# Full contraction rows for the context projections' fifth term and for the maxima's matmuls

## The chip, the cores and the metric

The kernel runs on the 8 cores of one Trainium2 chip, the same program on each, and no core talks to another. The time is the device time of the slowest core, in microseconds (us). TensorE is called PE, its weight loads PEld, VectorE DVE, ScalarE ACT, GpSimd POOL and SyncE's DMA queue SP.

## The reference, cut to what matters

```python
def _attn(xq, xc, Wq, Wk, Wv, Wo, bo):
    q = (xq @ Wq).reshape(B, N, HEADS, D_HEAD)      # 16 heads of 64
    k = (xc @ Wk).reshape(B, S, HEADS, D_HEAD)
    v = (xc @ Wv).reshape(B, S, HEADS, D_HEAD)
    scores = jnp.einsum('bnhd,bshd->bhns', q, k) * D_HEAD ** -0.5
    attn = jax.nn.softmax(scores, axis=-1)
    out = jnp.einsum('bhns,bshd->bnhd', attn, v).reshape(B, N, HEADS * D_HEAD)
    return out @ Wo + bo

x = _attn(_ln(x, g1, b1), _ln(x, g1, b1), Wq1, Wk1, Wv1, Wo1, bo1) + x   # x: 2048 x 256
x = _attn(_ln(x, g2, b2), context, Wq2, Wk2, Wv2, Wo2, bo2) + x          # context: 1601 x 192
x = _geglu_ff(_ln(x, g3, b3), Wp, bp, Wf, bf) + x
```

All is in float32.

## The kernel before, in words

Each core owns 256 of the 2048 queries and computes keys and values of all tokens itself. The work runs in 16 units: units 0 to 7 are the pairs of heads of layer 0 (self-attention, 2048 keys, 16 tiles of 128), units 8 to 15 those of layer 1 (1601 context keys, 13 tiles). A unit has one slot per tile of keys. In each slot PE makes the scores of both heads (`scores`, L528 and L534), ACT takes the exponential, POOL adds it up for the sums, and every second slot PE multiplies the probabilities of two tiles with the values (`weighted_values`, L548, 64 output columns).

Precision is kept by splitting: a number is its fp32r-rounded high part plus a low part. A key chunk is computed into a PSUM bank by a job `("k", T, j)` for unit T, chunk j of 4 (512 keys in layer 0, 400 or 402 in layer 1). ACT copies the high part (L775, semaphore `hi_ready`), then DVE subtracts and writes the low part (L927, which frees the bank: `taken(job)`). Tile `k_both[T % 2][a]` of head a holds the high part in its own 64 rows and the low part in the other 64. `q_hi[T % 2][a]` holds the high part of the queries in both halves.

The exponential needs an upper estimate of each query's largest score. Jobs `("max", T, j, i)` make it ahead of unit T, from the high parts alone: for chunk j and query tile i a pair of matmuls (L566, one per head a), each over 64 rows, head 0 in rows 0 to 63 and head 1 in rows 64 to 127, into three banks in turn. DVE reduces each (L864, `max_taken`); a job `("row", T)` turns the result into a row that the scores' second matmul uses.

The context has 192 columns. `projection(1)` (L512) gives five terms for the keys and values of layer 1: three over 128 rows, one over all rows of `ctx_rest` (high part of the last 64 columns in rows 0 to 63, low part in rows 64 to 127) with weight part 1, and the fifth over `ctx_rest`'s first 64 rows with weight part 3, the low part of the last 64 weight rows. The host stores these 64 weight rows twice, so that parts 1 and 3 have all 128 rows filled. `work_job` uses the terms at L603 (keys) and L616 (values, two tiles a job, 256 columns each).

The order of the work is written out by hand in `schedule()` and `unit_jobs(u)`. In unit u the jobs for unit T = u + 1 stand in these slots: layer 0: q at 0, k chunks at 1, 3, 5, 7, the eight max jobs at 3 to 10; layer 1: q at 0, k chunks at 0, 2, 3, 5, max jobs at 2 to 9. So a chunk's first pair (i = 0) comes with the next chunk's k job behind it in the same slot, and its second pair (i = 1) a slot later. Value jobs of a quarter stand in slots 9, 11, 13, 15 (layer 0) or 7, 8, 9, 11 (units 10 to 13); those of quarters 4 and 5 fill the boundary between the layers, where also unit 8's maxima stand. Unit 7 makes the four key chunks of unit 8. Before unit 0 steps with one job each build up the keys and values of unit 0.

Every engine goes through STEPS in this order by itself. DVE deviates in one thing: the low parts of k jobs are put in a list `late` and done in the next step that is a unit's slot, or that has maxima, after that step's reductions:

```python
            late = []
            for step in STEPS:
                maxima = [job for job in step.jobs if job[0] == "max"]
                for job in maxima:
                    job_part(job)
                if maxima or step.tile is not None:
                    for job in late:
                        job_part(job)
                    late = []
```

Of the kernel before, what the change touches and what calls it, by code (L numbers as in the profile page):

```python
# [11 lines left out]
P = 128  # L12
HALF = P // 2
# [13 lines left out]
CTX_REST = CTX_DIM - P  # L27
# [36 lines left out]
def layer_of(unit):  # L64
    return unit // PAIRS
# [154 lines left out]
COUNTS = Counts(STEPS)  # L220
# [21 lines left out]
def xattn_block(nc, x, ctx, cols, bias, wqk, wv, wo, wp, wf, out):  # L242
    number, bank_of, uses = COUNTS.number, COUNTS.bank, COUNTS.uses
# [4 lines left out]
    with stack:  # L248
        def sb(name, shape, dtype=FP32, within=stack):
            return within.enter_context(nc.sbuf_tensor(name, shape, dtype))  # L250

        def sem(name):
            return stack.enter_context(nc.semaphore(name))
# [5 lines left out]
        ctx_hi = sb("ctx_hi", [P, CTX_COLS], FP32R)  # L259
        ctx_lo = sb("ctx_lo", [P, CTX_COLS], FP32R)  # L260
        ctx_rest = sb("ctx_rest", [P, CTX_COLS], FP32R)
# [3 lines left out]
        q_hi = [[sb(f"q_hi{b}{a}", [P, QUERIES], FP32R) for a in range(2)] for b in range(2)]  # L265
# [23 lines left out]
        k_both, k_one = [], []  # L289
# [36 lines left out]
        def psum(name):  # L326
            return stack.enter_context(nc.psum_tensor(name, [P, BANK], FP32))

        score_banks = [psum(f"scores{n}") for n in range(2)]
        max_banks = [psum(f"max_scores{n}") for n in range(3)]  # L330
# [45 lines left out]
        hi_ready = sem("hi_ready")  # L376
# [13 lines left out]
        def taken(job):  # L390
            return work_taken[bank_of[job]]
# [7 lines left out]
        def _(sp):  # L399
# [25 lines left out]
            for step in STEPS:  # L425
                for job in step.jobs:
                    if job[0] == "k":
                        _, T, j = job
                        start, width = LAYERS[layer_of(T)].key_chunks[j]
                        sp.wait_ge(hi_ready, COUNTS.split[job] + 1)  # L430
# [34 lines left out]
        def _(pool):  # L465
# [11 lines left out]
            for step in STEPS:  # L477
                for job in step.jobs:
                    if job[0] == "split":
                        _, g, c = job  # L480
                        k = DIM_TILES * g + c

                        pool.wait_ge(xn_hi_ready, k + 1)
                        cut = slice(g * BANK, (g + 1) * BANK)
                        nc.gpsimd.tensor_tensor(xn_lo[:, c, cut], probs[:, k % RING, :],
                                                xn_hi[:, c, cut].bitcast(FP32), ALU.subtract).then_inc(xn_lo_ready, 1)
                if step.tile is None:
                    continue
                u, t = step.tile
                if not 0 < t < added_tiles(u):  # L490
                    continue
                g = tile_number(u, t)
                rows = LAYERS[layer_of(u)].tile_keys[t]
                acc = sums[0:rows, u % 2, :]
                if t == 1 and u >= 2:

                    pool.wait_ge(work_ready, number["sum", u - 2] + 1)
                if t > 1:
                    pool.wait_ge(sums_added, adds_through(u, t - 1))
                pool.wait_ge(probs_ready, g + 1)  # L500
                nc.gpsimd.tensor_tensor(acc, probs[0:rows, (g - 1) % RING, :] if t == 1 else acc,  # L501
                                        probs[0:rows, g % RING, :], ALU.add).then_inc(sums_added, 1)

        @block.tensor
        def _(pe):
            def projection(layer):

                if layer == 0:
                    return ([(c, P, xn_hi[:, c, :]) for c in range(DIM_TILES)]
                            + [(c, P, xn_lo[:, c, :]) for c in range(DIM_TILES)]  # L510
                            + [(2 + c, P, xn_hi[:, c, :]) for c in range(DIM_TILES)])
                return [(0, P, ctx_hi), (0, P, ctx_lo), (2, P, ctx_hi), (1, P, ctx_rest), (3, CTX_REST, ctx_rest)]  # L512

            def scores(u, t):
                g, b = tile_number(u, t), u % 2
# [38 lines left out]
            def max_pair(job):  # L554
                _, T, j, i = job
                start, width = LAYERS[layer_of(T)].max_chunks[j]
                if j == 0 and i == 0:
                    pe.wait_ge(hi_ready, COUNTS.split["q", T] + 1)
                if i == 0:
                    pe.wait_ge(hi_ready, COUNTS.split["k", T, j] + 1)  # L560
                for a in range(2):
                    n = COUNTS.max_number[job] + a
                    if n >= 3:
                        pe.wait_ge(max_taken, n - 2)
                    rows = slice(a * HALF, (a + 1) * HALF)
                    nc.tensor.matmul(max_banks[n % 3][:, 0:width], q_hi[T % 2][a][rows, i * P:(i + 1) * P],  # L566
                                     k_both[T % 2][a][rows, start:start + width],
                                     start=True, stop=True).then_inc(max_ready, 1)

            def work_job(job, unit_tiles):  # L570
# [20 lines left out]
                elif kind == "k":  # L591
# [6 lines left out]
                    if T == PAIRS and j == 0:  # L598
                        for k in range(2 * CTX_GROUPS):
                            pe.wait_ge(taken(("ctx", k)), uses["ctx", k])  # L600
                    terms = projection(layer_of(T))
                    for n, (part, rows, src) in enumerate(terms):
                        last = nc.tensor.matmul(work[:, 0:width], w_k[0:rows, part, :], src[0:rows, start:start + width],  # L603
                                                start=(n == 0), stop=(n == len(terms) - 1))
                elif kind == "v":
# [4 lines left out]
                    if Q == 0:  # L610
                        pe.wait_ge(xn_lo_ready, 2 * (n // 2) + 2)
                    terms = projection(layer)
                    for t in range(2 * n, min(2 * n + 2, LAYERS[layer].steps)):
                        m = LAYERS[layer].tile_keys[t]
# [51 lines left out]
            for step in STEPS:  # L666
                if step.tile is not None:
                    scores(*step.tile)
                    tiles += 1
                for job in step.jobs:  # L670
                    if job[0] == "max":
                        max_pair(job)
                    elif job[0] in WORK:
                        work_job(job, tiles)

                if len(behind) == 2 or step.copy_out is not None:
                    for tile in behind:
                        weighted_values(*tile)
                    behind = []
                if step.tile is not None:  # L680
                    behind.append(step.tile)
# [20 lines left out]
            for f in range(FF_TILES):  # L702
                if f >= 2:
                    pe.wait_ge(hidden_done, f - 1)
                for dst, col, done in ((ff_banks[2 * (f % 2)], FF + f * P, gate_ready),
# [3 lines left out]
                    for k, (part, src, c) in enumerate(terms):  # L709
                        if f == 0 and src is ctx_lo:  # L710
                            pe.wait_ge(ff_input_lo, 1)
                        last = nc.tensor.matmul(dst[:, 0:QUERIES], part[:, c, col:col + P], ff_input(src, c),  # L712
                                                start=(k == 0), stop=(k == len(terms) - 1))
# [107 lines left out]
        def _(dve):  # L821
# [153 lines left out]
            late = []  # L975
            for step in STEPS:
                maxima = [job for job in step.jobs if job[0] == "max"]
                for job in maxima:
                    job_part(job)
                if maxima or step.tile is not None:  # L980
# [3 lines that stand above are left out]
                for job in step.jobs:  # L984
                    if job[0] == "k":
                        late.append(job)
                    elif job[0] != "max":
                        job_part(job)
# [67 lines left out]
```

## Time and profile before

| what | us |
|---|---|
| median of 3 runs (634.68 to 635.1) | 634.69 |
| span of the profiled execution, its slowest core (5) | 633.3 |
| spans of the 8 cores | 627.6 to 633.3 |
| PE busy / PEld busy | 587.1 / 413.7 |
| DVE busy / ACT busy / POOL busy | 384.8 / 292.3 / 289.9 |

The profiled execution's own time isn't listed apart from its span; the median lies 1.4 us above the span. Busy times are the union of an engine's instructions. PE's matmuls are pipelined, so that their durations overlap, and what one costs is read from the distance between the starts. In a row of a timeline the form "64*128" is rows by columns of the weights, "64x512" the moving operand. The granted clock is given in tenths of full speed: 10 is 2.4 GHz, 5 is 1.2 GHz.

### The profile page before, as it was taken

How to read it: one execution, taken by the hardware profiler on the slowest of the kernel's cores; microseconds unless marked ns; L12 is line 12 of the kernel's file. 1: busy time of each engine (PE TensorE's matmuls, PEld its weight loads, DVE VectorE, ACT ScalarE, POOL GpSimd, SP SyncE). 2: the span in 40 equal slices, each digit the busy share in tenths (PEclk: the TensorE clock that was granted, in tenths of full speed). 3: DMA queues.
4: the chain of work that ended last, by engine and by line, in shares of the span. 5: the costliest groups of instructions: out<-in, count | busy, mean ns of one | idle time of the engine just before them, and what ended most of it. 6: DMA issues, size and time to landing. Idle time of an engine off the chain costs nothing.

```text
span 633.3 us, 9636 instructions; the slowest of 8 cores (627.6 to 633.3 us)
## 1 busy us (share of the span) xinstructions
PE 587.1 (93%) x3550; PEld 413.7 (65%) x3550; DVE 384.8 (61%) x671; ACT 292.3 (46%) x558; POOL 289.9 (46%) x228
## 2 busy tenths in 40 slices
PE   1689999999999999999999899999999999999568
PEld 0458676767777676776657566666666666666357
DVE  5865827577484836568352527577465737478945
ACT  2425555464646445464634254644454445454331
POOL 4510655546464655546640026456354535467400
PEclk9779999999999999999999779999999999999859
DMA  8311302121120402021100211203020202062000
GB/s 239 113 33 51 84 1 68 26 68 33 43 51 10 100 9 68 22 71 34 39 2 0 65 41 29 65 23 85 10 69 9 69 9 53 9 216 45 2 0 18
DMA packets 21052, 31.40 MB, mean 50 GB/s; under 512 B 3085, under 2 KB 13454, under 8 KB 20750
## 3 DMA queue, kind: packets, MB, share of 16 engines
q1 hardware_dynamic: 21006, 30.79, 18.7%
q8 instruction: 29, 0.48, 0.3%
q14 instruction: 17, 0.14, 0.1%
HBM read 15.53 MB, written 0.26 MB: 25 GB/s over the span
## 4 chain that ended last, share of the span: by engine, by line
PE 85%; DVE 7%; ACT 3%; DMA 2%; issue 2%; SPq 0%; DVEq 0%; ACTq 0%
PE attn_out L548 17%; PE work L616 13%; PE work L603 13%; PE scores L528 12%; PE max_scores L566 9%; PE scores L534 8%; PE scores L616 2%; PE work L653 2%; PE work L627 2%; DMA v_sb<-x 2%; PE max_scores L712 1%; PE work L645 1%; DVE xn_hi L849 1%; DVE xn_lo L851 1%; DVE part_max L864 1%
## 5 line engine op out<-in xcount | busy, mean ns | idle before, releaser
L501 POOL TENSOR_TENSOR sums<-sums,probs 128x512 f32<-128x512 f32 (+1 forms) x194 | 250.0, 1289 | 155.4 <-ACT probs L738 149.6
L738 ACT ACTIVATE probs<-scores 128x512 f32<-128x512 f32 (+1 forms) x232 | 136.4, 598 | 131.2 <-PE scores L534 124.2
L864 DVE TENSOR_REDUCE part_max<-max_scores 128x1 f32<-128x512 f32 (+2 forms) x256 | 149.3, 628 | 74.3 <-PE max_scores L566 71.8
L528 PE MATMUL scores<-q_hi,k_both 128*128 128x256 f32 (+1 forms) x464 | 137.8, 320 | 0.0
L548 PE MATMUL attn_out<-probs,v_sb 128*64 128x256 f32 (+1 forms) x928 | 126.2, 391 | 0.4 <-ACT probs L738 0.3
L528 PEld LDWEIGHTS scores<-q_hi,k_both 128*128 128x128 f32 (+1 forms) x464 | 87.1, 188 | 53.3 <-issue 33.4
L534 PE MATMUL scores<-q_lo,k_one 65*128 65x256 f32 (+1 forms) x464 | 120.8, 283 | 0.7 <-DMA q_lo<-max_rows 0.7
L775 ACT CAST k_both<-work 64x512 fp32r<-64x512 f32 (+2 forms) x122 | 64.9, 532 | 58.2 <-PE work L603 57.3
L927 DVE TENSOR_TENSOR k_both<-work,k_both 64x512 fp32r<-64x512 f32 (+2 forms) x122 | 76.6, 628 | 20.3 <-ACT k_both L775 18.0
L534 PEld LDWEIGHTS scores<-q_lo,k_one 65*128 65x128 f32 (+1 forms) x464 | 87.5, 188 | 2.0 <-issue 0.8
L548 PEld LDWEIGHTS attn_out<-probs,v_sb 128*64 128x64 f32 (+1 forms) x928 | 56.9, 136 | 41.7 <-issue 16.2
L501 POOL TENSOR_TENSOR sums<-probs 128x512 f32<-128x512 f32 x16 | 20.9, 1307 | 129.0 <-ACT probs L738 129.0
L566 PE MATMUL max_scores<-k_both,q_hi 64*128 64x512 f32 (+2 forms) x256 | 66.5, 484 | 5.2 <-ACT k_both L775 2.9
L787 ACT COPY v_sb<-work 128x512 f32<-128x512 f32 (+1 forms) x51 | 29.2, 573 | 67.0 <-PE work L616 67.0
L927 DVE TENSOR_TENSOR q_lo<-work,q_hi 64x256 fp32r<-64x256 f32 x30 | 12.6, 421 | 59.8 <-ACT q_hi L780 59.6
L566 PEld LDWEIGHTS max_scores<-k_both,q_hi 64*128 64x128 f32 x256 | 27.1, 191 | 26.3 <-DVE part_max L864 5.3
L616 PE MATMUL work<-w_v_parts,xn_hi 128*128 128x256 f32 x232 | 42.7, 286 | 0.0
L603 PE MATMUL work<-xn_hi,w_k 128*128 128x512 f32 x116 | 38.8, 415 | 0.0
L932 DVE RECIPROCAL sum_recip<-work 128x256 f32<-128x256 f32 x14 | 24.6, 1758 | 20.4 <-PE work L645 20.4
L616 PEld LDWEIGHTS work<-w_v_parts,xn_hi 128*128 128x128 f32 x232 | 33.6, 189 | 2.2 <-issue 2.2
L616 PE MATMUL work<-w_v_parts,ctx_hi 128*128 128x256 f32 (+1 forms) x82 | 26.3, 341 | 0.0
L603 PE MATMUL work<-ctx_hi,w_k 128*128 128x400 f32 (+1 forms) x64 | 25.7, 402 | 0.0
(136 smaller groups left out, 668.4 us busy)
## 6 DMA issues: line engine op xcount, KB each, us to landing
k_one<-k_both SPq DMA_DIRECT2D x64, 128.0 KB, 2.3
k_one<-k_both SPq DMA_DIRECT2D x48, 100.0 KB, 2.2
w_qk<-wqk SPq DMA_DIRECT2D x16, 256.0 KB, 3.2
v_sb<-x SPq DMA_DIRECT2D x4, 512.0 KB, 9.0
w_v<-wv SPq DMA_DIRECT2D x8, 256.0 KB, 3.4
w_o<-wo SPq DMA_DIRECT2D x16, 128.0 KB, 2.1
v_sb<-wp SPq DMA_DIRECT2D x1, 2048.0 KB, 10.1
k_one<-k_both SPq DMA_DIRECT2D x16, 100.5 KB, 2.2
```

Of the source, the lines that this page charges most:

```text
L501: nc.gpsimd.tensor_tensor(acc, probs[0:rows, (g - 1) % RING, :] if t == 1 else acc, probs[0:rows, g % RING, :], ALU.add).then_inc(sums_add ...
L528: nc.tensor.matmul(dst, k_both[b][a][:, cut], q_hi[b][a][:, :], start=True, stop=False)
L534: last = nc.tensor.matmul(dst, k_one[b][a][:, cut], q_lo[b][:, a, :], start=False, stop=True)
L548: last = nc.tensor.matmul(out_bank[a * HALF:(a + 1) * HALF, 0:QUERIES], v_sb[0:m, Q % 2, t, col:col + HALF], probs[0:m, g % RING, a * QUER ...
L566: nc.tensor.matmul(max_banks[n % 3][:, 0:width], q_hi[T % 2][a][rows, i * P:(i + 1) * P], k_both[T % 2][a][rows, start:start + width], sta ...
L603: last = nc.tensor.matmul(work[:, 0:width], w_k[0:rows, part, :], src[0:rows, start:start + width], start=(n == 0), stop=(n == len(terms) ...
L616: last = nc.tensor.matmul(work[0:m, (t % 2) * QUARTER:(t % 2 + 1) * QUARTER], src[0:rows, t * P:t * P + m], w_v_parts[Q % 2][0:rows, part, :],
L738: nc.scalar.activation(probs[0:m, g % RING, :], score_banks[g % 2][0:m, :], ACT.Exp, scale=SCALE).then_inc(probs_ready, 1)
L775: last = nc.scalar.copy(k_both[T % 2][a][rows, start:start + width], work[rows, 0:width])
L787: nc.scalar.copy(v_sb[0:m, Q % 2, 2 * n:2 * n + tiles, :], work[0:m, 0:tiles * QUARTER].rearrange("p (t n) -> p t n", n=QUARTER)).then_inc ...
L864: nc.vector.tensor_reduce(part_max[:, a * Q_TILES + i, j:j + 1], max_banks[n % 3][:, 0:width], AX.X, ALU.max).then_inc(max_taken, 1)
L927: last = nc.vector.tensor_tensor(lo, work_of(job)[rows, 0:width], hi.bitcast(FP32), ALU.subtract)
```

## The change

Three edits. The fifth term takes all 128 rows of `ctx_rest` and of weight part 3: it adds the product of both low parts. The matmuls for the maxima contract over all 128 rows of `k_both` and `q_hi`: they give the high part of the queries times the high and low part of the keys. Since they read the low parts, a chunk's first pair waits on `taken(("k", T, j))`, which DVE gives after the low part, instead of `hi_ready`, which ACT gives after the high part; and DVE does the list `late` at the head of each step outside the units.

```diff
-                return [(0, P, ctx_hi), (0, P, ctx_lo), (2, P, ctx_hi), (1, P, ctx_rest), (3, CTX_REST, ctx_rest)]
+                return [(0, P, ctx_hi), (0, P, ctx_lo), (2, P, ctx_hi), (1, P, ctx_rest), (3, P, ctx_rest)]
...
                 if i == 0:
-                    pe.wait_ge(hi_ready, COUNTS.split["k", T, j] + 1)
+                    pe.wait_ge(taken(("k", T, j)), uses["k", T, j])
                 for a in range(2):
                     n = COUNTS.max_number[job] + a
                     if n >= 3:
                         pe.wait_ge(max_taken, n - 2)
-                    rows = slice(a * HALF, (a + 1) * HALF)
-                    nc.tensor.matmul(max_banks[n % 3][:, 0:width], q_hi[T % 2][a][rows, i * P:(i + 1) * P],
-                                     k_both[T % 2][a][rows, start:start + width],
+                    nc.tensor.matmul(max_banks[n % 3][:, 0:width], q_hi[T % 2][a][:, i * P:(i + 1) * P],
+                                     k_both[T % 2][a][:, start:start + width],
                                      start=True, stop=True).then_inc(max_ready, 1)
...
                 maxima = [job for job in step.jobs if job[0] == "max"]
+                if step.tile is None:
+                    for job in late:
+                        job_part(job)
+                    late = []
                 for job in maxima:
                     job_part(job)
```

PE's instructions keep their order. In unit 0, slot 7 (the first pair of chunk 2 and the k job of chunk 3 behind it), PE's queue before:

```order
157 L534 MATMUL scores<-q_lo,k_one 128x256
158 L528 MATMUL scores<-q_hi,k_both 128x256
159 L534 MATMUL scores<-q_lo,k_one 128x256
160 L566 MATMUL max_scores<-k_both,q_hi 128x512 [waits max_taken,hi_ready]
161 L566 MATMUL max_scores<-k_both,q_hi 128x512 [waits max_taken]
162 L603 MATMUL work<-xn_hi,w_k 128x512 [waits work_taken0]
```

And with the change:

```order
157 L534 MATMUL scores<-q_lo,k_one 128x256
158 L528 MATMUL scores<-q_hi,k_both 128x256
159 L534 MATMUL scores<-q_lo,k_one 128x256
160 L565 MATMUL max_scores<-k_both,q_hi 128x512 [waits max_taken,work_taken1]
161 L565 MATMUL max_scores<-k_both,q_hi 128x512 [waits max_taken]
162 L602 MATMUL work<-xn_hi,w_k 128x512 [waits work_taken0]
```

Only the semaphore at row 160 is another, `work_taken1` in place of `hi_ready` (the lines behind L512 are one less).

On DVE the order changes before unit 0 alone. There, from the normalisation of the last token group on, before:

```order
41 L840 TENSOR_SCALAR v_sb<-v_sb,moments,rstd 128x256 x3
42 L957 CAST xn_hi<-probs 128x512 [waits work_taken1]
43 L957 CAST xn_hi<-probs 128x512 [waits work_taken2]
44 L864 TENSOR_REDUCE part_max<-max_scores 128x1 [waits max_ready] x2
45 L927 TENSOR_TENSOR k_both<-scores,k_both 64x512 [waits hi_ready]
46 L927 TENSOR_TENSOR k_both<-scores,k_both 64x512
47 L864 TENSOR_REDUCE part_max<-max_scores 128x1 [waits max_ready] x2
48 L957 CAST xn_hi<-probs 128x512 [waits work_taken0]
```

And with the change:

```order
41 L839 TENSOR_SCALAR v_sb<-v_sb,moments,rstd 128x256 x3
42 L926 TENSOR_TENSOR k_both<-scores,k_both 64x512 [waits hi_ready]
43 L926 TENSOR_TENSOR k_both<-scores,k_both 64x512
44 L956 CAST xn_hi<-probs 128x512 [waits work_taken1]
45 L956 CAST xn_hi<-probs 128x512 [waits work_taken2]
46 L863 TENSOR_REDUCE part_max<-max_scores 128x1 [waits max_ready] x4
47 L956 CAST xn_hi<-probs 128x512 [waits work_taken0]
```

The low part of the first key chunk (L927, now L926) moved ahead of the casts of token group 2 and of the reductions.

## Rows read from the trace of the kernel before

**Rows 1.** The page: PE's granted clock in 40 slices; the chain by engine.
```profile
PEclk9779999999999999999999779999999999999859
...
PE 85%; DVE 7%; ACT 3%; DMA 2%; issue 2%; SPq 0%; DVEq 0%; ACTq 0%
```
**Rows 2.** Timeline of PE, unit 1: start us, us, engine, line, operation, operands, form, count.
```profile
102.12 0.28 PE L534 MATMUL scores<-q_lo,k_one 65*128 65x256 f32 x1
102.33 0.49 PE L566 MATMUL max_scores<-k_both,q_hi 64*128 64x512 f32 x2
102.76 0.73 PE L603 MATMUL work<-xn_hi,w_k 128*128 128x512 f32 x2
103.33 0.63 PE L603 MATMUL work<-xn_lo,w_k 128*128 128x512 f32 x2
103.79 0.62 PE L603 MATMUL work<-xn_hi,w_k 128*128 128x512 f32 x2
...
104.82 0.50 PE L566 MATMUL max_scores<-k_both,q_hi 64*128 64x512 f32 x2
105.25 1.08 PE L548 MATMUL attn_out<-probs,v_sb 128*64 128x256 f32 x8
...
106.94 0.50 PE L566 MATMUL max_scores<-k_both,q_hi 64*128 64x512 f32 x2
```
**Rows 3.** Timeline of DVE in the same slots: reductions, then a low part.
```profile
105.35 1.29 DVE L864 TENSOR_REDUCE part_max<-max_scores 128x1 f32<-128x512 f32 x2 [0.57 <-PE max_scores L566]
106.67 1.39 DVE L927 TENSOR_TENSOR k_both<-work,k_both 64x512 fp32r<-64x512 f32 x2
```
**Rows 4.** Timelines of DVE and PE at chunk 0, in units 1 and 2.
```profile
96.87 1.39 DVE L927 TENSOR_TENSOR k_both<-work,k_both 64x512 fp32r<-64x512 f32 x2 [1.91 <-ACT k_both L775]
...
97.72 0.50 PE L566 MATMUL max_scores<-k_both,q_hi 64*128 64x512 f32 x2
...
133.33 1.39 DVE L927 TENSOR_TENSOR k_both<-work,k_both 64x512 fp32r<-64x512 f32 x2
...
133.91 0.49 PE L566 MATMUL max_scores<-k_both,q_hi 64*128 64x512 f32 x2
```
**Rows 5.** Timeline at the start of the kernel, chunk 1 of unit 0.
```profile
35.27 1.17 ACT L775 CAST k_both<-scores 64x512 fp32r<-64x512 f32 x2 [4.38 <-PE scores L603]
...
36.49 0.80 PE L566 MATMUL max_scores<-k_both,q_hi 64*128 64x512 f32 x2 [1.26 <-ACT k_both L775]
```
**Rows 6.** Boundary: timeline of one context value tile; window: busy us (count), clock, DMA.
```profile
335.20 0.39 PE L616 MATMUL work<-w_v_parts,ctx_hi 128*128 128x256 f32 x1
335.43 0.28 PE L616 MATMUL work<-w_v_parts,ctx_lo 128*128 128x256 f32 x1
335.55 0.28 PE L616 MATMUL work<-w_v_parts,ctx_hi 128*128 128x256 f32 x1
...
336.19 0.38 PE L616 MATMUL scores<-w_v_parts,ctx_hi 128*128 128x256 f32 x1
...
350.00:376.00 26.00, 22.92 (x84) 15.78 (x84) 10.78 (x23) 9.05 (x19) 0.21 (x1) 0.67 0.18 40
```
**Rows 7.** Timelines of DVE and PE in layer 1: chunk 0, twice; chunk 1.
```profile
400.18 1.16 DVE L927 TENSOR_TENSOR k_both<-work,k_both 64x400 fp32r<-64x400 f32 x2 [0.16 <-ACT k_both L775]
400.36 0.45 PE L566 MATMUL max_scores<-k_both,q_hi 64*128 64x400 f32 x2
...
427.36 1.16 DVE L927 TENSOR_TENSOR k_both<-work,k_both 64x400 fp32r<-64x400 f32 x2
...
426.47 0.45 PE L566 MATMUL max_scores<-k_both,q_hi 64*128 64x400 f32 x2
...
403.73 0.45 PE L566 MATMUL max_scores<-k_both,q_hi 64*128 64x400 f32 x2
...
406.08 0.45 PE L566 MATMUL max_scores<-k_both,q_hi 64*128 64x400 f32 x2
...
405.31 1.16 DVE L927 TENSOR_TENSOR k_both<-work,k_both 64x400 fp32r<-64x400 f32 x2
```

## The prediction

> **What bounds the kernel now.** I read the chain of waits first: 85% of the chain that ended last is TensorE (PE), and its granted clock is 0.9 or more except in slices 1, 2, 22, 23 and at the end [rows 1]. So what PE's own order costs or loses is what the time is made of. Next the timeline of PE in one unit of layer 0 [rows 2]: the reader is to see the distance between starts, not the durations (matmuls overlap). The two maxima matmuls of a pair are one row "x2" of 0.50, as long as one matmul alone: they run side by side. But the pair starts 0.21 after the last score matmul, where full 256-column matmuls stand 0.12 apart (335.43 to 335.55) [rows 2, 6]; the next matmul starts 0.43 after the pair, and the two after it need 0.57, where 512-column matmuls of 128 rows stand 0.23 apart (103.33 to 103.79 for two) [rows 2]. Going into 64 rows costs 0.09; coming out costs 0.19 over a full stream (0.43 - 0.23), and the next weight load another 0.10. Last the timeline of VectorE (DVE) beside it [rows 3], which shows when the low part of a key chunk is there.
>
> **The fifth term** (L512). One value tile of a context quarter takes 335.20 to 336.19 = 0.99 for five matmuls; five full ones at 0.12 take 0.60 [rows 6]. Gain 0.39 when a full matmul follows; 0.19 when the values follow (they take 64 columns and pay 0.09 and 0.10 for a switch of their own). For a k chunk, where the same switches stand around 400 columns, I take the same. There are 52 value tiles (13 in each of 4 quarters) and 32 k jobs.
> - Boundary between the layers (26 tiles, a k job of no unit): the four jobs before y gain 8 x 0.39 = 3.1, the seven tiles before ln 2.7, the two before q 0.6 (ScalarE's copies of xq_t then gate), the two before the first maxima 0 (ScalarE's q_hi copies gate), the seven among and behind the maxima 3.0: **-9.4**.
> - Unit 7's four k jobs, each before a score matmul: **-1.6**.
> - Units 10 to 13, 26 tiles, four of them before the values: **-9.3**.
>
> **A pair of maxima, full rows.** Before a 512-column matmul it now takes 0.21 + 0.43 + 0.57 = 1.21 from the last score to the third matmul behind; full, 0.12 + 4 x 0.233 = 1.05: gain 0.15. Before the values it is 0.64 now and 0.12 + 0.233 + 0.233 + 0.09 = 0.68 then: loss 0.04. With 400 columns one stream less is lost: gains 0.20 and 0.01. Right behind a wait the weight load is bare: 0.10 less. Rows weigh both sides of the pair. The Trainium skill, TensorE: Matmul & The Clock Gate, Part 3, says that matmuls in distinct row groups run concurrently; by that alone the change would give up one stream in each of the 128 pairs, some 26 us (an estimate), and get nothing back. The switch costs in the rows repay it.
>
> **The wait for the low parts** (the new wait_ge at i = 0). Behind it on PE stand the pair, the next k or v job, the scores and the values: all of it. DVE takes the low part of chunk j after the reductions of the pair ahead, and this order within units isn't changed.
> - Layer 0, chunks 1 to 3. Pair i = 1 starts at 104.82; DVE reduces from 105.35 and ends the low part at 106.67 + 1.39 = 108.06; pair i = 0 started at 106.94 [rows 2, 3]. From pair to low part is 3.24, less 0.10 because the first matmul's weights are loaded ahead, plus 0.05 for the release (36.44 to 36.49 [rows 5]) = 3.19, against 2.12: **+1.07** three times per unit. The four other legs (i = 0 to i = 1) gain 0.15 less the bare load 0.10, 0.18 in all; the last pair before the values costs 0.13 on its way out.
> - Layer 0, chunk 0: the low part ends at 96.87 + 1.39 = 98.26, the pair started at 97.72; in other units 134.72 against 133.91 [rows 4]. +0.59 in three units, +0.86 in four. The sum per unit is 0.59 - 0.18 + 3.21 + 0.13 = 3.75 or 4.03; seven units: **+27.4**.
> - Start of the kernel: DVE's new order puts chunk 0's low part ahead of the casts of group 2, 1.4 earlier; the pair stands behind the transposes anyway: 0. Chunks 1 to 3: the pair starts 0.05 after ScalarE's high part [rows 5]; now DVE's 1.39 lies between: 3 x 1.4 = 4.2. PE then stands still 2.7 at a time, and some of the work behind may run at half the clock: +1.0 (bounds 0 and 5, as 5 is about half of the PE work between 44 and 56). **+5.2**.
> - Layer 1, chunk 0: the low part ends at 401.34, the pair started at 400.36: +1.03 in five units; where DVE first splits a value weight, 428.52 against 426.47: +2.10 in two [rows 7]. Sum 9.4. Chunk 1: 403.73 to 405.31 + 1.16 = 2.74, - 0.10 + 0.05 = 2.69, against 2.35 to 406.08 [rows 7]: +0.34; what the k job between gains is swallowed. Chunks 2 and 3 are ready in time: slots 6 and 8 come a slot or more later after their low part than slot 4 does. The rest of a unit: chunk 1's k job and pair -0.30, the pair out of chunk 1's wait +0.09, the last k job with its pair -0.59, the last four pairs -0.34. Together 0.34 - 1.14 = -0.80; seven units -5.6. With the waits and the tiles above: 9.4 - 5.6 = **+3.8**, tiles apart.
> - The boundary's own maxima (unit 8) find keys that DVE finished in unit 7: no wait.
>
> The sum: -9.4 - 1.6 - 9.3 + 27.4 + 5.2 + 3.8 = +16.1. The other engines have time: DVE, ScalarE and GpSimd shift with PE. The span of 633.3 becomes 649.4; the sum is made against that span, and the median of the runs is 1.4 above it, so **651**. Waits are worth some 52 gross, gains 36.
>
> **Rivals.**
> - A, the sum: 651, own range 644 to 660 (gains 20% off, start clock 0 to 5). Chance 0.58.
> - B, the other side: in layer 0 PE's waits are hidden, since DVE would have the low part by the time the pair is due. Then 27.4 becomes -3.0 (the pairs' gain) and the time 620.6. It decides at 1.07: so much sooner would the low part have to be there. For it: the low part is needed one slot after its high part, and in layer 1 chunk 1 lacks only 0.34. Against: DVE takes the reductions first, by order, and its 1.29 and 1.39 [rows 3] stand back to back behind the pair. 0.07.
> - C, the clock at the boundary stays up: 350 to 376 had 0.67 [rows 6], so 26 x 0.33 / 0.5 = 17 us at the low level, with maxima that wait for DVE's reductions ahead of it. Full rows and closer tiles might keep it at 2.4 GHz: some 10 us of streams at half of their time, -5: 646. 0.18.
> - D, the clock falls in layer 0: PE now pauses 1.07 in each 5.6, and the boundary stretch fell to 0.67 with PE busy 22.92 of 26. If a third of the 7 x 4 x 5.6 = 157 us in which maxima stand ran at 1.2 GHz: +26, 677. Against: at the start PE paused 1.26 before 36.49 [rows 5], and slice 3 (from 47) has 0.9 again [rows 1]. 0.12.
> - E, a 64-row matmul isn't dearer than a full one: the gains of 84 fifth terms (some 24) don't come: 675. Against: 0.99 for five matmuls. The Trainium skill, TensorE: Matmul & The Clock Gate, "Why this matters for your kernels", has a small-K matmul take the time of a full one, its gain being concurrency alone; by that widening changes nothing. 0.05.
>
> **The numbers.** A and C carry 0.76 between them; 641 to 665 takes in A with the bounds of its terms, C, and a weak form of D. The least that a measurement of this kernel tells from no change is 0.2%, 1.3 us. Faster is B and what of A and C could end there, 0.08; within 0.2% 0.02; slower 0.90.
>
> **What would show it.** After: PE idle before the maxima, put down to DVE's k_both, some 1.1 at three chunks of four in units 0 to 6, 1.0 to 2.1 at chunk 0 in layer 1, 0.3 to 1.0 at chunk 1; the two maxima matmuls 0.23 apart, no 0.21 ahead of them; a context value tile in 0.60; the period of two slots in layer 0 up from 4.61 to some 5.6; the stretch 330 to 350 shorter by 6. Wrong it would be if the pairs in layer 0 start without idle time before them (B), if PEclk falls below 0.9 in slices 4 to 20 (D), or if slices at the boundary show 9 (C).

## The result and the profile after

The changed kernel takes 654.44 us (median of 4 runs) beside 634.89 us for the kernel before: 1.0297 times the time, interval 1.0281 to 1.0314. It is slower, by 19.5 us. One of its four executions (668.12) fell in the chip's slower state and is in the median but not in the ratio; the others took 653.54 to 654.84. The forecast was 651, range 641 to 665.

The page of the changed kernel, granted clock in 40 slices and the chain by engine and by line:

```profile
PEclk9889899999999999999999998899999798999959
...
PE 71%; DVE 18%; issue 4%; ACT 3%; DMA 2%; SPq 0%; DVEq 0%
PE attn_out L548 14%; PE work L602 10%; PE work L615 10%; PE max_scores L565 10%; PE scores L528 9%; PE scores L534 7%; DVE k_both L926 7%; DVE part_max L863 6%; PE work L652 2%; DMA v_sb<-x 2%; PE work L626 2%; PE max_scores L711 1%; PE scores L615 1%; PE work L644 1%; PE scores L602 1%
```

DVE's share of the chain went from 7% [rows 1] to 18%, with the low parts (L926) and the reductions (L863) in it. Counted from 0, as the prediction counts them, slices 21 to 23 hold the end of unit 7 and the boundary (to 385.3), and they stand at 9 where slices 22 and 23 had 7: the sign that the prediction named for rival C. Slice 4 has 8, the sign named for rival D; it is unit 0. The other new dips, slices 24, 25, 31 and 33, lie in units 8, 9, 12 and 13.

The line of the maxima: idle time of PE before it, and who ended it (us, times):

```profile
L565 PE MATMUL max_scores<-k_both,q_hi x256: 339/393/796, 29.6 to 588.3; 128*128 128x512 f32 x64, 128*128 128x400 f32 x48, 128*128 128x402 f32 x16
its engine sat idle before it (us, times) until:
  DVE k_both L926: 68.2, 63
  issue: 37.9, 30
  DVE part_max L863: 6.7, 15
```

(The times count PE's matmuls and weight loads both, so the waits are about half as many. The entry "issue" belongs to the low parts too: the pairs of chunk 0 stand in it, with 1.20 before 418.65 and 2.26 before 447.70, and it shrinks to 0.9 in the kernel below whose maxima stand a slot later.) The same leg of layer 0 as in [rows 2], PE and then DVE:

```profile
108.79 0.28 PE L534 MATMUL scores<-q_lo,k_one 65*128 65x256 f32 x1
108.91 0.63 PE L565 MATMUL max_scores<-k_both,q_hi 128*128 128x512 f32 x2
...
112.11 0.72 PE L565 MATMUL max_scores<-k_both,q_hi 128*128 128x512 f32 x2 [0.89 <-DVE k_both L926]
```

```profile
109.35 1.29 DVE L863 TENSOR_REDUCE part_max<-max_scores 128x1 f32<-128x512 f32 x2 [0.98 <-PE max_scores L565]
110.67 1.39 DVE L926 TENSOR_TENSOR k_both<-work,k_both 64x512 fp32r<-64x512 f32 x2
```

The pair is 0.12 behind the last score matmul, not 0.21; the pair is 0.63 long instead of 0.50, as its two matmuls now follow each other. From pair to pair it is 112.11 - 108.91 = 3.20, where it was 2.12 and 3.19 was forecast; the low part ends at 112.06, 0.05 before the pair. And a context value tile, from 362.54 to 363.13 = 0.59 instead of 0.99 [rows 6]:

```profile
362.54 0.28 PE L615 MATMUL scores<-w_v_parts,ctx_hi 128*128 128x256 f32 x1
...
363.13 0.28 PE L615 MATMUL scores<-w_v_parts,ctx_hi 128*128 128x256 f32 x1
```

What the forecast did not have in this form is the clock. Windows of the changed kernel: unit 0 behind chunk 0's wait, the boundary, and unit 9 behind chunk 0's wait (busy us of PE, PEld, DVE, ACT, POOL, then the granted clock):

```profile
68.00:72.00 4.00, 4.00 (x15) 3.03 (x15) 1.47 (x3) 1.24 (x3) 1.12 (x1) 0.62 0.35 79
...
365.00:391.00 26.00, 20.69 (x134) 17.44 (x133) 13.62 (x32) 13.93 (x29) 0.04 (x1) 1.00 0.15 40
414.00:418.00 4.00, 3.45 (x21) 2.52 (x19) 1.44 (x4) 3.64 (x9) 0.34 (x1) 1.00 0.00 0
418.00:422.00 4.00, 3.35 (x13) 2.48 (x15) 1.61 (x3) 1.72 (x4) 2.55 (x2) 0.65 0.45 117
```

The boundary, at 0.67 before [rows 6], is at 1.00; but the clock is at its low level behind chunk 0's wait in units 0, 8, 9 and 13 for some 3 us each, and in unit 12 for some 7. The leg from chunk 0's first pair to chunk 1's takes 5.72 in unit 10, where the clock stayed up, and 7.30 in unit 9.

Where the time went, by the starts of each unit's first score matmul (L528) on the profiled core (the slowest of its execution, so not the same core in every kernel), as differences from the kernel before; the bounds are the start, unit 0, unit 7, unit 8 and the end of the span:

| us against before | to unit 0 | units 0 to 6 | unit 7 and boundary | units 8 to end |
|---|---|---|---|---|
| forecast | +5.2 | +27.4 | -11.0 | -5.5 |
| changed kernel | +2.1 | +28.9 | -15.4 | +3.0 |

The first column has to be read with care. Core 5 of the kernel before reached unit 0 at 57.8, with PE's clock low for 17 us on the way; its seven other cores were there at 52.1 to 54.9. On the median of the eight cores the changed kernel is 3.6 later (58.1 for 54.5). In the other columns the median core differs by less than 1 us from the profiled one.

### The profile page after: what moved, and what is told of

Read it like the earlier page. It is cut to its first block, busy times and chain, and to the rows that moved or that the text cites. A ratio compares the mean times of both kernels' runs of the same rounds, so it can differ in the third digit from the quotient of the medians.

```text
span 652.0 us, 9636 instructions; the slowest of 8 cores (647.7 to 652.0 us)
## 1 busy us (share of the span) xinstructions
PE 560.9 (86%) x3550; PEld 426.2 (65%) x3550; DVE 385.3 (59%) x671; ACT 291.3 (45%) x558; POOL 290.2 (45%) x228
## 4 chain that ended last, share of the span: by engine, by line
PE 71%; DVE 18%; issue 4%; ACT 3%; DMA 2%; SPq 0%; DVEq 0%
PE attn_out L548 14%; PE work L602 10%; PE work L615 10%; PE max_scores L565 10%; PE scores L528 9%; PE scores L534 7%; DVE k_both L926 7%; DVE part_max L863 6%; PE work L652 2%; DMA v_sb<-x 2%; PE work L626 2%; PE max_scores L711 1%; PE scores L615 1%; PE work L644 1%; PE scores L602 1%
## 5 line engine op out<-in xcount | busy, mean ns | idle before, releaser
L863 DVE TENSOR_REDUCE part_max<-max_scores 128x1 f32<-128x512 f32 (+2 forms) x256 | 149.1, 627 | 100.4 <-PE max_scores L565 99.9
L528 PE MATMUL scores<-q_hi,k_both 128*128 128x256 f32 (+1 forms) x464 | 134.4, 312 | 0.0
L548 PE MATMUL attn_out<-probs,v_sb 128*64 128x256 f32 (+1 forms) x928 | 129.1, 398 | 0.4 <-ACT probs L737 0.3
L565 PE MATMUL max_scores<-k_both,q_hi 128*128 128x512 f32 (+2 forms) x256 | 82.8, 402 | 50.4 <-DVE k_both L926 31.0
L528 PEld LDWEIGHTS scores<-q_hi,k_both 128*128 128x128 f32 (+1 forms) x464 | 87.5, 189 | 47.8 <-issue 31.7
L926 DVE TENSOR_TENSOR k_both<-work,k_both 64x512 fp32r<-64x512 f32 (+2 forms) x122 | 76.6, 628 | 20.5 <-ACT k_both L774 18.2
L565 PEld LDWEIGHTS max_scores<-k_both,q_hi 128*128 128x128 f32 x256 | 40.8, 194 | 63.8 <-DVE k_both L926 37.2
L926 DVE TENSOR_TENSOR q_lo<-work,q_hi 64x256 fp32r<-64x256 f32 x30 | 12.6, 421 | 57.0 <-ACT q_hi L779 56.8
L602 PE MATMUL work<-xn_hi,w_k 128*128 128x512 f32 x116 | 37.2, 402 | 0.0
L602 PEld LDWEIGHTS work<-xn_hi,w_k 128*128 128x128 f32 x116 | 21.8, 193 | 4.8
```

The costliest lines, as they stand in the source:

```text
L528: nc.tensor.matmul(dst, k_both[b][a][:, cut], q_hi[b][a][:, :], start=True, stop=False)
L548: last = nc.tensor.matmul(out_bank[a * HALF:(a + 1) * HALF, 0:QUERIES], v_sb[0:m, Q % 2, t, col:col + HALF], probs[0:m, g % RING, a * QUER ...
L863: nc.vector.tensor_reduce(part_max[:, a * Q_TILES + i, j:j + 1], max_banks[n % 3][:, 0:width], AX.X, ALU.max).then_inc(max_taken, 1)
L926: last = nc.vector.tensor_tensor(lo, work_of(job)[rows, 0:width], hi.bitcast(FP32), ALU.subtract)
```

## The experiments

Each was timed beside the kernel before. The same table, for all:

| us against before | to unit 0 | units 0 to 6 | unit 7 and boundary | units 8 to end | median us |
|---|---|---|---|---|---|
| fifth term alone | 0.1 | 0.0 | -12.8 | -15.3 | 607.24 |
| waits alone | 1.2 | 34.1 | -0.2 | 40.2 | 732.8 |
| maxima and waits, 64-row fifth term | 2.0 | 27.5 | -2.8 | 19.5 | 684.03 |
| maxima a slot later | 3.9 | -2.0 | -14.5 | -20.7 | 601.39 |
| low parts first on DVE | 3.1 | 20.4 | -14.8 | 2.2 | 646.70 |
| k job first on PE | 3.1 | 8.1 | -15.4 | 0.0 | 631.19 |
| changed kernel, waits filled | 3.9 | 27.3 | -14.8 | -4.5 | 646.82 |
| waits alone, filled | 5.3 | 29.8 | 0.7 | 17.3 | 688.29 |
| slot later, start reordered | -2.8 | -2.1 | -14.9 | -21.2 | 594.45 |

**The fifth term alone.** The kernel before with one edit:

```diff
-                return [(0, P, ctx_hi), (0, P, ctx_lo), (2, P, ctx_hi), (1, P, ctx_rest), (3, CTX_REST, ctx_rest)]
+                return [(0, P, ctx_hi), (0, P, ctx_lo), (2, P, ctx_hi), (1, P, ctx_rest), (3, P, ctx_rest)]
```

> The kernel before with the fifth term over 128 rows and nothing else. Theory (leaving the 64-row form saves 0.39 us per group, 0.19 us before the values): 9.4 at the boundary, 1.6 in unit 7, 9.3 in the value tiles of units 10 to 13, and now that no wait swallows it 7 x 1.16 = 8.1 in the k jobs of layer 1: -28, 607 us; 602 if the clock stays up at the boundary too. Rival (a 64-row matmul costs what a full one does): no change, 634 to 635 us.

Measured 607.24, ratio 0.9566 (0.9552 to 0.9580). Rival E is out: a matmul of 64 rows among full ones costs 0.39 more than a full one, as the rows said. The parts came less exactly than the sum: -12.8 up to unit 8 where -11.0 was reckoned, as the clock at the boundary rose on four of the eight cores, and -15.3 behind it where -17.4 was.

**The waits alone.** 64-row maxima and fifth term as before, but the wait on the low parts and DVE's list ahead outside the units:

```diff
-                    pe.wait_ge(hi_ready, COUNTS.split["k", T, j] + 1)
+                    pe.wait_ge(taken(("k", T, j)), uses["k", T, j])
...
+                if step.tile is None:
+                    for job in late:
+                        job_part(job)
+                    late = []
```

> The kernel before with the wait for the low parts and DVE's list at the head of the steps outside the units, but 64-row maxima and a 64-row fifth term. Theory (the waits are what costs): layer 0 about 7 x 4.3 = 30 us, layer 1 chunk 0 9.4 and chunk 1 3, the start 2 to 4, clock falls behind the waits 5 to 8: +50 to +55, 685 to 690 us. Rival (the waits are mostly hidden and the serial pairs cost the time): under 650 us.

Measured 732.8, in six runs from 710.64 to 747.39. With that spread no interval is given, and the stage table has the run of 710.64. The rival is out, but the theory is short by 20 us even in the shortest run. The excess is in layer 1 (40.2, where the theory has about 20). A later run takes it up.

**Maxima and waits, with the fifth term at 64 rows.** The changed kernel with `(3, CTX_REST, ctx_rest)` back.

> The changed kernel with the fifth term back at 64 rows. Theory: the changed kernel's time plus 24 us (less than the 28 that the fifth term gives alone, as waits swallow a part), plus up to 6 if the clock at the boundary falls again: 678 to 684 us. Rival (a 64-row matmul costs what a full one does): 654 us. If 64-row matmuls are what lets the clock fall at the boundary, this one keeps it up as its maxima are full but its value tiles are not: then 678.

Measured 684.03, ratio 1.0768 (1.0748 to 1.0789): 29.6 above the changed kernel. Units 0 to 6, which have no fifth term, are the same (27.5 and 28.9 less unit 0's fall of the clock). The boundary stood at 0.86 to 0.89 on all eight cores, against 0.61 to 0.68 before and 0.93 to 1.00 in the changed kernel; with the fifth term alone it was 0.67 on four cores and 0.87 on four. The wide maxima raised it on all cores, and not the waits: the waits with 64-row maxima (the run before this one) left it at 0.60 to 0.67, and at 0.61 to 0.74 once they were filled (a run below). The wide fifth term alone raised it on four cores of eight.

**Maxima a slot later.** The changed kernel with

```diff
-        for n, t in enumerate(range(3, 11) if layer == 0 else range(2, 10)):
+        for n, t in enumerate(range(4, 12) if layer == 0 else range(3, 11)):
...
-        slots[12 if layer == 0 else 10 if Q is not None else 11].append(("row", T))
+        slots[12 if layer == 0 else 11].append(("row", T))
```

> The changed kernel with all max jobs of a unit one slot later (and the row job of layer 1 at slot 11). Theory: every wait for low parts in the units is hidden, and with them the clock falls: layer 0 from +29 to -3, layer 1 about -23: 598 to 603 us. Rival (PE merely waits elsewhere, for the reductions or at the unit's end, since DVE sets the pace): over 630 us.

Measured 601.39, ratio 0.9471 (0.9455 to 0.9487). All of the units' waits are gone; 7 of the 63 entries are left, those of the start, and the granted clock no longer falls behind chunk 0 in any unit. The maxima's line in its profile:

```profile
L565 PE MATMUL max_scores<-k_both,q_hi x256: 338/389/795, 30.9 to 536.2; 128*128 128x512 f32 x64, 128*128 128x400 f32 x48, 128*128 128x402 f32 x16
its engine sat idle before it (us, times) until:
  DVE k_both L926: 14.5, 7
```

Units 0 to 6 are 2.0 faster than before (3.0 was reckoned for the pairs), so the waits in layer 0 are worth 28.9 + 2.0 = 31, 1.6 of it unit 0's fall of the clock, and wide rows do no harm: this kernel is 5.9 us below the fifth term alone.

**DVE's low parts first.** The changed kernel with the condition `step.tile is None` around the first pass over `late` taken off, so that in the units too the low parts go ahead of the reductions.

> The changed kernel with DVE's list of low parts ahead of the reductions in the units' slots too. Theory: in layer 0 the low part of chunks 1 to 3 then waits for its high part only, about 0.9 us sooner than now for each, and the reductions are late instead, which the third bank covers but for about 0.3: -0.6 to -0.9 x 21 = -13 to -19; in layer 1 chunk 1 gains up to 0.9 x 7 = 6; chunk 0 is not touched: 630 to 640 us. Rival (the wait is set by when the high part is there, not by DVE's order): 654 us.

Measured 646.70, ratio 1.0187 (1.0172 to 1.0203): 7.7 gained, where 14 to 24 were expected. DVE in layer 0:

```profile
108.20 1.39 DVE L926 TENSOR_TENSOR k_both<-work,k_both 64x512 fp32r<-64x512 f32 x2 [1.47 <-ACT k_both L774]
109.62 2.48 DVE L863 TENSOR_REDUCE part_max<-max_scores 128x1 f32<-128x512 f32 x4
```

DVE now stands 1.47 idle for the high part with a pair's maxima waiting, and the reductions come late enough for PE to want their banks: its idle time until part_max rose from 6.7 to 29.2. I had the loss at 0.3 per chunk; most of the wait only changed its name.

**The k job first on PE.** The changed kernel with the k job inserted ahead of the slot's max job.

```diff
-            slots[t].append(("k", T, j))
+            slots[t].insert(len([job for job in slots[t] if job[0] != "max"]), ("k", T, j))
```

> The changed kernel with the k job of a slot ahead of its pair of maxima on PE. Theory: the k job's 1.4 us covers the wait of 1.07 (and 0.6 to 0.9 at chunk 0) in layer 0, and in layer 1 0.9 of chunk 0's 1.0 or 2.1; chunk 1's wait in layer 1 stays: layer 0 -32, layer 1 -6 and -7 for the clock: 608 to 615 us. Rival (only the distance from the pair ahead counts, so the next chunk's low part comes as much later): no gain for every second chunk, over 630 us.

Measured 631.19, ratio 0.994 (0.9924 to 0.9957), some 20 above the middle of the expected range and inside the rival's. Layer 0 gave 21 of the 32. The waits of chunks 0, 1 and 2 are gone there, but chunk 3's first pair stands in slot 9, where there is no k job to go ahead of it, and waits as before:

```profile
117.09 0.73 PE L565 MATMUL max_scores<-k_both,q_hi 128*128 128x512 f32 x2 [1.02 <-DVE k_both L926]
```

In seven units that is 7.2 of the 11 us that are missing. Of the rest, a part is that the two pairs of a chunk now stand 0.95 apart (103.41 and 104.36), and the second wants banks that DVE has not reduced. Layer 1 gave none of chunk 1's wait, since there the low part comes behind the second pair, which itself now stands behind a k job: idle 1.68 before 377.28, where the changed kernel had 0.76. The rival had this much right. In units 8, 9 and 10 the profiled core's clock falls behind that wait.

**The waits filled.** What is the clock worth? The changed kernel with matmuls that no result needs ahead of the waits in the units, of the pair's width, into the bank that the pair overwrites; the waits' ends stay where they are:

```diff
+                fill = 0
+                if i == 0 and T > 0 and T != PAIRS:
+                    fill = (2, 4, 4, 4)[j] if T < PAIRS else ((10 if T in (11, 13) else 5), 5, 0, 0)[j]
+                if fill:
+                    n = COUNTS.max_number[job]
+                    if n >= 3:
+                        pe.wait_ge(max_taken, n - 2)
+                    for _ in range(fill):
+                        nc.tensor.matmul(max_banks[n % 3][:, 0:width], q_hi[T % 2][0][:, i * P:(i + 1) * P],
+                                         xn_hi[:, 0, 0:width], start=True, stop=True)
                 if i == 0:
                     pe.wait_ge(taken(("k", T, j)), uses["k", T, j])
```

> The changed kernel with matmuls that no result needs ahead of each wait for low parts in the units (2 to 10 full ones of the pair's width, into the pair's own bank, sized to end about when the wait would). The waits stay as long. Theory (behind the long waits of chunk 0 the clock fell to 1.2 GHz, which costs 1.5 to 2.7 us each, five times): the waits' own time stays and the falls go: 644 to 648 us, with PEclk at 9 in all slices from 4 to 36. Rival (the falls cost nothing, or come from elsewhere): 654 us or, with the extra matmuls, more.

Measured 646.82, ratio 1.0187 (1.0171 to 1.0203): PE does more and the kernel is 7.6 us faster. Its granted clock, and the same window of unit 9 as above, now at the high level:

```profile
PEclk9989999999999999999999999999999999999959
```

```profile
418.00:422.00 4.00, 4.00 (x26) 3.21 (x26) 1.83 (x4) 1.57 (x3) 2.33 (x3) 1.00 0.49 124
```

Units 8 to the end are at -4.5 where the forecast without clock falls was -5.5, and units 0 to 6 at +27.3 where it was +27.4. Unit by unit, the five units with a fall of the clock took 9.1 less than in the changed kernel (1.5 to 1.7 each in units 0, 8, 9 and 13, 2.7 in unit 12), and of the others none but unit 7 with the boundary differs by more than 0.1. So the waits end when they did, and only the clock behind them changed.

**The waits alone, filled.** The same insertion in the kernel with the waits alone.

> The run with the waits alone (64-row maxima and fifth term; 711 to 747 us) with the same matmuls ahead of its waits. Theory (what it took beyond 685 us was the clock, which fell more often and stayed low for longer): 680 to 690 us and a narrow spread. Rival (64-row maxima and waits together cost the time in another way): over 705 us with the clock up.

Measured 688.29 (687.67 to 689.0), ratio 1.0841 (1.0824 to 1.0858): inside the range, and the spread of 37 us is gone. Two windows, layer 1 without and with the filling:

```profile
404.00:650.00 246.00, 233.24 (x1188) 150.57 (x1188) 126.81 (x223) 102.60 (x204) 106.18 (x84) 0.86 0.18 47
```

```profile
405.00:628.00 223.00, 220.46 (x1271) 148.23 (x1270) 127.13 (x224) 102.71 (x204) 106.62 (x84) 0.99 0.20 51
```

So what set that kernel's six runs 22 to 59 us above this one was the clock. Without its 5 to 8 us of clock falls the theory of the waits alone was some 680, so 8 us are not accounted for; on the profiled core 5 of them are in layer 1 (17.3, where 12.4 was reckoned). In the changed kernel itself the units' waits are worth 646.82 - 601.39 = 45 us with the clock held up and 53 us with its falls, and those of the start 4; the forecast had 52 for all, 1 of it clock.

**A slot later, and the start reordered.** The kernel with the maxima a slot later, and at the start of the kernel a value job (for chunk 1 the next k job too) between each k job and its first maxima:

```diff
-             *parts("split", 3), ("k", 0, 1), max_job(0, 2), ("v", 0, 0), max_job(0, 3), ("k", 0, 2), max_job(0, 4),
-             ("v", 0, 1), max_job(0, 5), ("k", 0, 3), ("v", 0, 2), max_job(0, 6), ("v", 0, 3), max_job(0, 7),
+             *parts("split", 3), ("k", 0, 1), ("v", 0, 0), ("k", 0, 2), max_job(0, 2), ("v", 0, 1), max_job(0, 3),
+             max_job(0, 4), ("k", 0, 3), max_job(0, 5), ("v", 0, 2), ("v", 0, 3), max_job(0, 6), max_job(0, 7),
```

> The kernel with the maxima a slot later (601.4 us), and the value jobs of the start moved between each k job and its first maxima. Theory: the three waits of 1.4 us at the start, each behind 1.3 us for the high part, are covered by value tiles of 1.4 us: -3 to -4 us, 597 to 598.5 us. Rival (the start is set by VectorE's and GpSimd's splits of the tokens, not by PE's order): 601 us.

Measured 594.45, ratio 0.9359 (0.9338 to 0.9379): below both kernels, 40 us under the one before. It gained 6.7 at the start (4.9 on the median core), more than expected. PE's idle time ahead of the first pairs of chunks 1 to 3, which was 2.68, 2.69 and 1.25, is 0, 0.19 and 0: ACT's 1.2 for the high part is covered too. In return a pair waits 1.16 for DVE's reductions.

## Why the prediction was near, and where it missed

- **The waits in layer 0** (+27.4): measured +28.9, and +27.3 with the clock held up. The 1.6 between them is unit 0's fall of the clock. Each leg came as worked out, 3.20 for 3.19. Rival B is out: the low part ended 0.05 to 0.06 before every first pair of chunks 1 to 3 in units 0 to 6, on all eight cores.
- **The fifth term** (-20.3 in the changed kernel): a tile takes 0.59; alone and unswallowed the edit gave 27.7 (634.97 to 607.24) of the 28 expected, 1.8 more before unit 8 and 2.1 less behind it than reckoned.
- **The full-row pairs**: 0.12 ahead of the pair, 0.23 between its matmuls; units 0 to 6 at -2.0 with no waits, -3.0 forecast. With the waits filled in both, they are at +27.3 with wide maxima and at +29.8 with 64-row ones. Two matmuls side by side in 64 rows each were worth less than the way in and out of the 64-row form.
- **The boundary** (-11.0) came at -15.4. The step that failed is that the sum left the clock at the boundary as it was: rival C (0.18) came true, 0.67 to 1.00. The term was short by 4.4, and 5 had been put on C. (In the term the seven last tiles stand with 3.0, where 7 x 0.39 is 2.7.) The clock's share can be read from the fifth term alone: its four cores at 0.67 need 57.9 from the start of unit 7 to that of unit 8, for 67.9 before, and the changed kernel's profiled core at 1.00, with wide maxima too, needs 52.5.
- **Layer 1** (-5.5) came at +3.0. The step that failed is that only the waits' own length counts. Rival D's mechanism was real but I put it in layer 0 and behind the waits of 1.07; it struck behind chunk 0, where PE stands 1.2 to 2.4 idle behind a unit's first slots, in units 8, 9, 12 and 13, and once in unit 0. Behind the waits of chunks 1 to 3 in units 0 to 6, 0.9 idle each, it never fell. Filled waits give 7.5 back in layer 1 (+3.0 to -4.5).
- **The start** (+5.2) came at +2.1 on the profiled core and at +3.6 on the median of the cores; five other kernels with the same start have +2.7 to +5.9 by their medians. The waits came as worked out: idle time of 2.69, 2.69 and 1.25 ahead of the first pairs of chunks 1 to 3, where it was 1.26, 1.26 and 0, makes 4.1 of the 4.2. The step that missed is the 1.0 for the clock. The slowest core before had it low for 17 us there, the changed kernel's for 10, in three pieces; on the other cores it was low for 0 to 7 us before and for 3 to 10 with the change. So this part depends on the core, and what the kernel has in it wasn't tried.

So of the four stages that make up 651 against 654.4 one was right within 1.5 us (units 0 to 6). The other three missed, all by the clock or in part by it, with -4.4 at the boundary, +8.5 in layer 1 and -3.1 at the start, and these partly cancelled. The sign was safe; that the sum was close is in part luck.

Open is why the clock fell behind chunk 0 in four of seven units of layer 1 and not in the others, though units 10 and 12 have the same waits (2.26 idle). It isn't a matter of the unit: in the same execution cores 3 and 5, with the same program and waits, had their falls in units 10, 12, 13 and 14, and none in units 0, 8 and 9. The filling shows that PE's idleness is the cause, not which of it.

## What to carry to other kernels

A change that makes work cheaper and adds one wait should be priced wait by wait: what must be finished, behind which other work it queues on its engine, and when its reader is due. Here gains of 34 us (601.39 beside 634.97) were lost to waits in the units of 53 us, 8 of them clock, that vanish when the reader stands one slot later. When a small matmul interrupts a stream of full ones, read the distance from the start before it to the second start behind it, as its own duration shows nothing of what it costs. And look at the granted clock behind each new pause: if filling the pause with idle work makes a kernel faster, the pause costs more than its length.

## What the runs showed of the hardware

- Into a matmul of 64 rows 0.09 us, out of it 0.19, and 0.10 on the next weight load, at 2.4 GHz: 0.39 for one 64-row matmul among full ones.
- The granted clock at the boundary differed with the form of the matmuls at nearly the same work: 0.61 to 0.68 with 64-row maxima and fifth term, 0.67 or 0.87 with the fifth term full, 0.86 to 0.89 with the maxima full, 0.93 to 1.00 with both. Full maxima also keep PE busy for longer and the full fifth term makes the stretch shorter, so that form and density aren't told apart.
- The same pause of PE lowers the clock in one unit and not in another, and on one core and not on its neighbour: 1.20 idle before a fall in unit 9 on core 4, 1.19 idle with no fall there on core 5.
- Waits with 64-row maxima let a kernel spread over 37 us from run to run; with matmuls that nobody needs in the waits it spread over 1.3.
